# Moving the first group's output projection, residual and norm to the end of the attention stage

### What does this kernel compute?

```python
x = _layernorm(x + _L0_attn_ref(x, L0_attn_w_qkv, L0_attn_w_out), axis=-1)
x = _layernorm(x + _L0_ffn_ref(x, L0_ffn_router_w, L0_ffn_w13, L0_ffn_w2), axis=-1)
# attention: softmax(q k^T / sqrt(8)) v, heads joined, times w_out       (x is 4 x 1024 x 128)
# ffn: probs = softmax(x router^T); top 2 of 8, weights / (their sum + 1e-6)
#      h = silu(x w_gate[e]) * (x w_up[e]); y = sum over the 2 of weight * (h w2[e])
```

### What does the change do?

Step numbers before and after, with 64 steps and `AHEAD` = 8: `project_out(0)` on TensorE and `residual(0)` on VectorE go from step 47 to step 55. The statistics, moments and the added epsilon, which stood at steps 48, 49, 50 and 51, follow the residual at once, at step 55, behind the last join. The last `turn_out` of the stage and its `normalize` go from step 60 to step 58; `turn_x1` and TensorE's `route` from 58 to 60. VectorE's `inverse_root` and `norm1` go from 57 to 59, `keep_x1T` from 58 to 60, ranking and shares (and ScalarE's router exponentials) from 59 to 61, `keep_shares` from 62 to 63. On VectorE `normalize` of step 58 now comes ahead of `inverse_root`. The amount of work is the same.

```diff
                 if n == AT_PROJECT:
                     residual(0)
-                for t in range(GT):
-                    if n == AT_PROJECT + 1 + t:
+                    for t in range(GT):
                         residual_statistics(0, t)
-                if n == AT_PROJECT + 1 + GT:
                     moments(0)
-                if n == AT_PROJECT + 2 + GT:
                     add_eps(0)
+                if n == LAST_TURN:
+                    normalize(n // PER_QUAD - 1)
                 if n == AT_X1 - 1:
                     inverse_root(0)
                     norm1(0)
...
                     share(0)
-                if n == LAST_TURN:
-                    normalize(n // PER_QUAD - 1)
                 if n == AT_SHARES:
                     keep_shares()
...
-AT_PROJECT = AT_TURN + 1
-AT_X1 = ENTRIES - AHEAD + 2
+AT_PROJECT = ENTRIES - AHEAD - 1
+LAST_TURN = ENTRIES - AHEAD + 2
+AT_X1 = LAST_TURN + 2
 AT_ROUTE = AT_X1 + 1
-LAST_TURN = AT_X1 + 2
-AT_SHARES = AT_X1 + 4
+AT_SHARES = ENTRIES - 1
```

### Where does the old version spend its time?

The page is one execution under the profiler, slowest core; times in us unless marked ns, Lnnn a source line. Parts: engine busy times, 40 slices in busy tenths (PEclk is TensorE's granted clock), DMA queues, the critical chain, the costliest instruction groups (busy, mean ns, idle before and its releaser), DMA issues.

```text
span 153.8 us, 4277 instructions; the slowest of 8 cores (152.9 to 153.8 us)
## 1 busy us (share of the span) xinstructions
PE 141.0 (92%) x1776; PEld 98.2 (64%) x1776; DVE 119.9 (78%) x215; ACT 99.3 (65%) x149; POOL 25.7 (17%) x36
## 2 busy tenths in 40 slices
PE   0798979999999999999999999999999999999960
PEld 0332556555665665655656665677899999999950
DVE  4059989898998989989999999845189895466763
ACT  3345458998998898897888787879732672323100
POOL 7913600320330330230000001010001100001000
PEclk9999999999999999999999999999999999999999
DMA  3571356373173300000000000000090004500011
GB/s 101 110 182 34 77 145 138 86 195 105 31 162 107 103 7 0 5 1 4 1 5 1 4 1 7 0 5 0 6 253 19 6 0 52 223 4 0 0 34 34
DMA packets 6290, 8.64 MB, mean 56 GB/s; under 512 B 992, under 2 KB 3776, under 8 KB 6272
## 3 DMA queue, kind: packets, MB, share of 16 engines
q1 hardware_dynamic: 5888, 7.99, 20.2%
q10 hardware_dynamic: 384, 0.40, 1.1%
HBM read 6.30 MB, written 0.28 MB: 43 GB/s over the span
## 4 chain that ended last, share of the span: by engine, by line
PE 70%; issue 11%; ACT 7%; DVE 4%; DMA 4%; POOL 1%; POOLq 0%; DVEq 0%; ACTq 0%
PE psO L515 19%; PE wide L499 11%; PE wide L480 10%; ACT probs L767 5%; PE psO L655 5%; PE wide L614 5%; PE wide L616 4%; PE wide L615 4%; DMA w_qk_sb<-w_qkv 2%; PE psM L556 2%; DMA KX<-k_parts 2%; DVE maxima L875 2%; PE psM L550 1%; PE psO L445 1%; PE wide L445 1%
## 5 line engine op out<-in xcount | busy, mean ns | idle before, releaser
L875 DVE TENSOR_REDUCE maxima<-wide 128x2 f32<-128x1024 f32 x64 | 77.5, 1222 | 5.7 <-PE wide L480 4.6
L767 ACT ACTIVATE probs<-wide 128x1024 f32<-128x1024 f32 x64 | 65.1, 1023 | 10.5 <-PE wide L499 8.7
L515 PE MATMUL psO<-probs,VX 128*32 128x128 f32 x1024 | 40.4, 278 | 0.0
L480 PE MATMUL wide<-KX,QX 32*128 32x512 f32 x128 | 31.8, 495 | 2.2 <-DMA KX<-k_parts 0.9
L515 PEld LDWEIGHTS psO<-probs,VX 128*32 128x32 f32 x1024 | 24.3, 109 | 13.0 <-issue 11.4
L499 PE MATMUL wide<-QX,KX 32*128 32x256 f32 x256 | 31.0, 325 | 0.0
L499 PEld LDWEIGHTS wide<-QX,KX 32*128 32x128 f32 x256 | 18.7, 183 | 10.3 <-issue 8.6
L835 ACT ACTIVATE silu_sb<-wide 128x512 f32<-128x512 f32 x16 | 9.6, 599 | 17.2 <-PE wide L616 17.1
L614 PE MATMUL wide<-x1T_hi,w_hi 128*128 128x256 f32 x64 | 20.6, 322 | 0.0
L480 PEld LDWEIGHTS wide<-KX,QX 32*128 32x128 f32 x128 | 11.9, 183 | 10.0 <-DVE KX L865 3.0
L616 PE MATMUL wide<-x1T_hi,w_lo 128*128 128x256 f32 x64 | 18.1, 283 | 0.0
(11 more groups left out here) (118 smaller groups left out, 108.9 us busy)
## 6 DMA issues: line engine op xcount, KB each, us to landing
w_in<-w SPq DMA_DIRECT2D x8, 256.0 KB, 3.4
share_in<-share_scratch SPq DMA_DIRECT2D x2, 768.0 KB, 5.8
w_sb<-w SPq DMA_DIRECT2D x8, 128.0 KB, 3.6
KX<-k_parts SPq DMA_DIRECT2D x3, 256.0 KB, 4.4
xT_sb<-xT SPq DMA_DIRECT2D x2, 256.0 KB, 3.5
share_in<-share_scratch SPq DMA_DIRECT2D x2, 256.0 KB, 4.3
QX<-q_parts SPq DMA_DIRECT2D x3, 128.0 KB, 2.4
KX<-k_parts ACTq DMA_DIRECT2D x2, 128.0 KB, 2.6
```

The lines of the kernel that those rows point to most:

```text
L480: last = nc.tensor.matmul(target[:, head * BANK:(head + 1) * BANK], QX[rows, at, token:token + P], KX[rows, at, half * BANK:(half + 1) * B ...
L515: last = nc.tensor.matmul(psO[at:at + VCOLS, pg % 2 * P:(pg % 2 + 1) * P], VX[:, j * KT + k, 2 * pair + head, :], probs[:, n % PBUF, head ...
L767: nc.scalar.activation(probs[:, n % PBUF].rearrange("p h t -> p (h t)"), wide[buffer_of("scores", n)][:, :], ACT.Exp, scale=SCALE).then_in ...
L875: nc.vector.tensor_reduce(maxima[:, pg % 2, half, :, tile], wide[buffer_of("maxima", m)][:, :].rearrange("p (h k) -> p h k", h=2), AX_X, A ...
```

### How long did it take before?

| what | value |
|---|---|
| median of 3 runs | 155.9 us (155.84 to 155.91) |
| the profiled execution's own time | 155.63 us |
| its span, slowest core | 153.8 us (all cores 152.9 to 153.8) |
| TensorE, matmuls | 141.0 us, 92% of the span |
| VectorE | 119.9 us, 78% |
| ScalarE | 99.3 us, 65% |
| granted TensorE clock | 1.000 on the slowest core |
| row maxima (L875) | 64 of 1222 ns |
| exponentials (L767) | 64 of 1023 ns |

### What happened to the run time?

Change in run time: +0.31%.

The changed kernel takes 156.31 us (median of 9 runs) against 155.84 us for the kernel before, measured with it: a ratio of 1.0031, with a 95% interval of 1.0020 to 1.0042. It is slower by about 0.5 us. Disturbed runs, over 1.5% longer than the fastest of their kernel, are left out of every ratio; here it is one of the nine (166.55 us), in which the cores of one die showed a lower granted clock.

A forecast was written before the change was run, and what follows sets the result against it. The prediction took TensorE and VectorE together to bound the kernel through step 55. The turn of the shares 0.6 to 0.8 us later, less 0.4 us given back, was taken as plus 0.2 us: 156.1 us, range 155.4 to 156.7 us.

The forecast's parts named there:

- the same: Whole kernel: the case of an unchanged time, chance 0.35, against 0.31 for faster and 0.34 for slower.
- What the steps around 47 give back: Stretch that the projection, residual and statistics leave: gives back 0.2 to 0.56 us if only the turn still costs; 0.4 us taken.
- TensorE and VectorE bound that stretch together: Through step 55: both engines set the pace; from 73.29 us TensorE busy throughout, VectorE for 10.27 of 10.88 us.
- The projection comes back in full on the last eight steps: Ahead of the scores of step 56: the projection's 0.64 us delays exponentials 56 and 57 by some 0.6 us.
- wait for the residual: Behind the last join: the turn of the last maxima also waits for the residual; no separate size given.
- The last turn of outputs waits for the copy behind exponential 57, and the norm reaches the turn of x about when TensorE does: Last steps: the earlier last turn waits for ScalarE's copy; VectorE's norm and TensorE reach the turn of x about together; unsized.
- The last turn no longer waits for the ranking: Last turn of outputs: its wait for the ranking goes, named as what improves, with no size given.
- The router's wait: Ahead of the turn of the shares: the router, a pair of steps later, loses its 2.1 us reserve; wait about 0.2 us.
- The turn of the shares 0.6 to 0.8 us later, counted from the same start of the last stretch: End of the last stretch: following the orders, this turn comes some 0.6 to 0.8 us later, less the 0.4 us given back.
- What follows keeps TensorE busy, so the rest shows in the end: Behind the turn of the shares: TensorE stays busy, so the remaining delay reaches the end, plus 0.2 us.

### Why was the prediction right or wrong?

The prediction was 156.1 us, 155.4 to 156.7 us, with "the same" as the likeliest of three nearly even cases. The kernel took 156.31 us, a ratio of 1.0031 (1.0020 to 1.0042): inside the range, but slower by some 0.3%, and the point forecast had less than half of the loss.

The main cause of the measured outcome: the first group's projection, 0.64 us of TensorE, costs 0.55 us ahead of the scores of step 56 and gave back only 0.24 us where it stood, at step 47. That is 0.31 us lost. The second cause is the router, which comes a pair of steps later and makes the turn of the shares on TensorE, behind the first expert's gate, 0.33 us later, against 0.14 us that the new order wins ahead of the gate. That is 0.19 us lost. The sum is -0.24 + 0.55 + 0.33 - 0.14 = +0.50 us; the times say +0.47 us. The terms are distances between the same instructions of TensorE in the traces of each kernel, as medians of the cores.

- **What the steps around 47 give back: forecast 0.4 us, measured 0.24 us.** This is the term of the sum that was mis-sized. The stretch from TensorE's turn of outputs at step 45 to that at step 53 went from 11.51 to 11.27 us. I had set the bounds, 0.2 to 0.56 us, by an earlier stretch of the same length, taken about the middle, and did not ask how much of the projection's time would be idle without it. In the changed kernel TensorE has 0.24 us of idle time there, in which it waits for ScalarE's exponentials to free a score buffer; where the remaining 0.16 us of the projection's 0.64 us went is not shown.
- **TensorE and VectorE bound that stretch together: not borne out for the part of VectorE that was moved.** With the later order of the last steps and only the statistics moved out of the stretch, the projection left at step 47, VectorE had 0.45 us less to do and the stretch took the same 11.51 us. VectorE's statistics cost nothing there; the whole gain was the projection's with its residual.
- **The projection comes back in full on the last eight steps: nearly right, 0.55 of 0.64 us, but by other waits.** With the new order and the projection left at step 47, the stretch from the turn at step 53 to the first product of the gate was 11.73 us; with the projection at 55 it is 12.28 us. The exponentials of steps 56 and 57 started 0.65 us later (forecast some 0.6 us). On TensorE the wait of 0.36 us for VectorE's last join went, and no wait for the residual took its place, where the prediction had one. What did take its place is a wait of 0.26 us for ScalarE's copy: 0.64 - 0.36 + 0.26 = 0.54 us. With the projection at 54, among the last maxima, neither wait was there and the stretch was 12.03 us.
- **The last turn of outputs waits for the copy behind exponential 57, and the norm reaches the turn of x about when TensorE does: right.** The wait is 0.26 us, and the norm ended at 103.96 us with the turn of x at 104.10 us. With the projection left at step 47 the copy's wait is not there, so it is a cost of the projection and not of the order.
- **The last turn no longer waits for the ranking: right, but not priced.** Before, it waited 0.17 us for it; the new order with the projection left at step 47 won 0.14 us ahead of the gate.
- **The router's wait: right in kind, too small in size.** I put it at 0.2 us and it is 0.33 us. The shares had 2.12 us to spare ahead of their turn and came 2.30 us later against the gate. That makes 0.18 us, which is about the forecast; left out were the 0.14 us that pass between the end of the shares on VectorE and the start of their turn on TensorE. With the arithmetic of the experts' weights left out of the changed kernel, the distance from the gate to the turn of the shares returned from 1.14 to the 0.81 us of before, and the ratio fell from 1.0031 to 1.0014.
- **The turn of the shares 0.6 to 0.8 us later, counted from the same start of the last stretch: right,** 0.41 + 0.33 = 0.74 us, though in part by luck, as the router's wait was 0.13 us over its forecast and the unpriced gain of the order 0.14 us. Less 0.24 instead of 0.4 us, it makes 0.50 us. The prediction's own sum of these terms was 0.2 to 0.4 us and it then took the lower end; with that end the point missed by a further 0.14 us.
- **What follows keeps TensorE busy, so the rest shows in the end: right.** From the turn of the shares to the end the two kernels differ by 0.04 us.

The two halves of the change do need each other. With the projection moved alone TensorE stood idle for 1.15 us until the norm was ready, and even with that wait filled by products of zeros the kernel took a ratio of 1.0068. The order alone took 1.0008 (0.9998 to 1.0019), which the times can't tell from no change, while the traces say 0.19 us more.

### What carries over to other kernels?

A small piece of work costs what is left of it after the idle time that its place has anyway, and the waits that it makes for others come on top. The same 0.64 us of TensorE cost 0.24 us at step 47, where TensorE would else have waited for buffers. They cost 0.30 us at step 54, where they filled a wait of 0.36 us for VectorE. At step 55 they cost 0.55 us: they filled that wait too, but held up ScalarE so that TensorE later waited 0.26 us for its copy. So before moving a piece away from "the bottleneck", look in the chain of waits for what would be next to hold the pace there, and at the new place for what the engine held up has to deliver next. And when a whole chain is shifted as one, check the slack of its last member, with the time between two engines counted in: 2.12 us of reserve ahead of the turn of the shares were less than the shift of 2.30 us by one pair of steps.

### What did the runs show of the hardware that was not expected?

A wait of TensorE of 1.15 us in the middle of a busy kernel came before a fall of its granted clock on some of the cores. In the profiled run of the kernel with the projection moved alone, TensorE of core 3 was idle for 1.16 of 4 us. Its clock then stood at 0.50, 1.2 instead of 2.4 GHz, from about 104 to 114.5 us, and its span became 159.2 us while the seven others, with the same wait, took 154.4 to 154.9 us. All four runs of that kernel took 157.9 us or more. In them one, one, three and four of the eight cores had a mean clock of 0.988 or lower, not the same ones each time. In 29 runs of the kernel before on the same chip no core was below 0.989. With ten products of zeros in the same wait, on another chip, four runs took 156.74 to 157.06 us and no core's mean clock was below 0.990. In one of seven runs of the kernel before on that chip a core stood at 0.981, so the clock can also fall without this wait.

That the fall follows from the wait is what these runs bear out; the chip differs in the last comparison. Why the wait let the clock fall in nine of 32 cases and spared 23 is open, and only one profile shows when it fell.

The Trainium skill, page "TensorE: Matmul & The Clock Gate", section "What's actually happening", says that "the default state is throttled, and activity releases the throttle". These runs agree in kind: idle time came before the fall to 0.50, and with products without any use in its place the clock stayed at its upper level.
